# Router path of a core's own tiles first, output projection begun beside the last expert pieces

**Profile.** How to read it: one execution, slowest core, us unless ns; L and a number is a source line. 1 busy time by engine, 2 the same in 40 slices (tenths; PEclk the granted TensorE clock), 3 DMA queues, 4 the chain that set the end, 5 groups by cost and what they waited for, 6 DMA issues and landing times.

```text
span 2681.8 us, 39780 instructions; the slowest of 8 cores (2602.0 to 2681.8 us)
## 1 busy us (share of the span) xinstructions
PE 2146.1 (80%) x12867; PEld 1206.5 (45%) x12867; DVE 953.7 (36%) x2025; ACT 974.2 (36%) x1930; POOL 577.9 (22%) x677
## 2 busy tenths in 40 slices
PE   1238889988998889888988899888988798976744
PEld 1225446444554446444644465445644464442311
DVE  4723342424233422333143324242334224421436
ACT  3313443434334443434243434443344324441000
POOL 0041222222222122212222222222222222221000
PEclk9759999999999999999998999999989999988877
DMA  8732999998999899999999999999898989999687
GB/s 276 148 71 49 179 177 175 161 182 160 177 168 178 164 178 171 172 174 169 165 179 176 157 172 173 182 170 179 165 175 168 184 149 179 180 177 306 175 253 217
DMA packets 112965, 470.10 MB, mean 175 GB/s; under 512 B 52848, under 2 KB 57200, under 8 KB 83056
## 3 DMA queue, kind: packets, MB, share of 16 engines
q0 software_dynamic: 95248, 386.26, 81.0%
q1 hardware_dynamic: 16240, 80.06, 8.6%
q10 hardware_dynamic: 1280, 1.25, 0.1%
HBM read 1373.41 MB, written 84.08 MB: 543 GB/s over the span
## 4 chain that ended last, share of the span: by engine, by line
PE 58%; DMA 26%; issue 6%; DVE 5%; ACT 3%; DVEq 1%; ACTq 1%; POOL 1%; another core or an unknown queue 0%; SPq 0%; POOLq 0%
DMA ring<-wall,widx 19%; PE PM L499 19%; PE PA L421 11%; PE PM L521 10%; PE PA L389 8%; PE PA L467 3%; DMA wring<-watt 3%; DMA xn_scr<-xn_tmp 2%; DMA attn_out<-ao_scr 2%; PE PM L478 1%; DVE resid L956 1%; PE PA L439 1%; PE PA L454 1%; PE PA L441 1%; PE PA L397 1%
## 5 line engine op out<-in xcount | busy, mean ns | idle before, releaser
L499 PE MATMUL PM<-ring,xT 128*128 128x384 bf16 x4096 | 762.9, 344 | 141.8 <-DMA ring<-wall,widx 138.8
L499 PEld LDWEIGHTS PM<-ring,xT 128*128 128x128 bf16 x4096 | 411.7, 102 | 453.8 <-issue 221.2
L521 PE MATMUL PM<-ring,hT 128*128 128x512 bf16 x1536 | 381.5, 402 | 81.8 <-DMA ring<-wall,widx 39.8
L421 PE MATMUL PA<-xnT,wring 128*128 128x512 bf16 x1536 | 347.6, 379 | 0.0
L1029 POOL DMA_INDIRECT ring<-wall,widx x192 | 197.1, 1027 | 691.1 <-PE PM L499 331.0
L619 ACT ACTIVATE sl<-gs 128x192 f32<-128x192 f32 x256 | 92.9, 363 | 674.6 <-DVE gs L921 659.1
L1024 POOL DMA_DIRECT2D ring<-wall x190 | 107.2, 564 | 810.4 <-PE PM L499 497.0
L521 PEld LDWEIGHTS PM<-ring,hT 128*128 128x128 bf16 x1536 | 152.9, 102 | 280.2 <-issue 131.4
L921 DVE TENSOR_SCALAR gs<-PM 128x192 f32<-128x192 f32 x256 | 91.3, 357 | 497.9 <-PE PM L499 489.4
L389 PE MATMUL PA<-wring,xnT 128*128 128x256 bf16 x2048 | 241.1, 276 | 28.3 <-issue 26.8
L928 DVE TENSOR_TENSOR gs<-gs,sl 128x192 f32<-128x192 f32 x256 | 91.7, 358 | 416.8 <-ACT sl L623 378.0
(11 more groups left out here) (121 smaller groups left out, 1915.8 us busy)
## 6 DMA issues: line engine op xcount, KB each, us to landing
ring<-wall POOLq DMA_DIRECT2D x190, 1536.0 KB
wring<-watt POOLq DMA_DIRECT2D x64, 512.0 KB
y4b<-y_scr SPq DMA_DIRECT2D x16, 2048.0 KB, 18.1
xstage<-x_tiles SPq DMA_DIRECT2D x16, 1024.0 KB, 16.2
resid<-x_tiles SPq DMA_DIRECT2D x1, 8192.0 KB, 31.0
out<-resid SPq DMA_DIRECT2D x16, 512.0 KB, 11.4
xn_scr<-xn_tmp SPq DMA_DIRECT2D x8, 512.0 KB, 10.9
ao_scr<-atst SPq DMA_DIRECT2D x32, 128.0 KB
```

What stands on the lines that cost most here:

```text
L421: mm = tensor.matmul(out=PA[bank][:], lhsT=wring[w % NW][:, k * HD:(k + 1) * HD], rhs=xcols(k, tg * 512, 512), start=(k == 0), stop=(k == ...
L499: mm = tensor.matmul(out=PM[bank][:, 0:384], lhsT=xT[b % 2][:, k * P:(k + 1) * P], rhs=buf[:, k * 384:(k + 1) * 384], start=(k == 0), stop ...
L521: mm = tensor.matmul(out=PM[bank][:], lhsT=hT[:, j * P:(j + 1) * P], rhs=buf[:, j * 1024 + c * 512: j * 1024 + (c + 1) * 512], start=(j == ...
```

**Starting point.**

| what | before |
|---|---|
| median of the runs | 2674.97 us |
| the profiled execution's own time | 2683.41 us |
| span of its slowest core (core 3) | 2681.8 us |
| span of its fastest core (core 6) | 2602.0 us |
| TensorE (PE) busy, share | 2146.1 us, 80% |
| VectorE, ScalarE, GpSimd busy | 953.7, 974.2, 577.9 us |
| first expert matmul of core 3 starts | 250.08 us |
| last down projection matmuls start | 2454.91 us |
| first output projection matmul starts | 2471.17 us |
| chain that ended last, by engine | PE 58%, DMA 26%, issue 6%, DVE 5% |
| DMA: moved, mean rate | 470.10 MB, 175 GB/s |

**Reference program.**

```python
xn = layernorm(x)
# attention: 16 heads of 128, causal, rope and rms norm on q and k
qkv = einsum('btc,oc->bto', xn, W_qkv)
q, k = rms_norm(rope(q)), rms_norm(rope(k))
attn = softmax(where(causal, q @ k.T / sqrt(128), -1e9)) @ v
attn_out = einsum('btc,oc->bto', attn, W_o)
# experts: top 4 of 32 per token, weights renormalised
w, idx = top_k(softmax(xn @ gate), 4)
g, u = split(einsum('TD,EDF->TEF', xn, gate_up_proj))
ffn = sum_e router[e] * einsum('TEF,EFD->TED', u * silu(g), down_proj)
out = x + attn_out + ffn
```

**Patch.** Three parts.

At the start, the input stage has 7 buffers of 8 KB per partition instead of 9, placed so that ring buffers 0 to 2 and two weight buffers are free from the start; the normalised tiles have 4 buffers instead of 2, and ScalarE's queue stores them; the small tables move from the SyncE to the ScalarE queue. ScalarE evacuates both transposed halves of tiles 8 to 15. VectorE does the layer norm of tiles 12 to 15 before it works out the places of the routing table (route_places), not after. Three ring pieces are loaded once tile 7 has landed, instead of after tiles 11, 12 and 14 are normalised.

In the schedule, all attention steps are spread over the expert steps before the last 22 (TX not counted), instead of the last 8, and each of the last 8 expert steps is followed by one of the first 8 output projection steps.

At the end, the 16 pieces of W_o use eleven buffers: the four old ones and seven in the upper part of the ring, filled once the last block has begun its down projection. The expert results come through three buffers instead of four, the SyncE queue only reads them, and the ScalarE queue writes the output. VectorE takes up two sums for every three W steps from the second column group on, instead of one sum with every W step of the second and fourth groups.

```diff
-NX = 9
+NX = 7
-SPARE = 8
+SPARE = 22
 def schedule():
-    att, exp = attention_steps(), expert_steps()
-    slots = [i for i, st in enumerate(exp) if st[0] != "TX"][:-SPARE]
+    att, exp, wo = attention_steps(), expert_steps(), output_steps()
+    every = [i for i, st in enumerate(exp) if st[0] != "TX"]
+    slots, ends = every[:-SPARE], every[-NT:]
...
+        if i in ends:
+            out.append(wo[ends.index(i)])
     assert pos == len(att)
-    return out + output_steps()
+    return out + wo[NT:]
...
+    y4b = [at(f"y4b{i}", [P, 2 * D], F32, off) for i, off in enumerate((RING, RING + 16384, M0))]
+    wend = [at(f"wend{i}", [P, 2048], BF16, RING + 32768 + i * 4096) for i in range(7)]
+    xstage = [at(f"xstage{i}", [P, D], F32, off) for i, off in enumerate(
+        (M0, M0 + 8192, AT, AT + 25600, RING + 36864, RING + 45056, RING + 53248))]
+    xn_tmp = [at(f"xn_tmp{i}", [P, D], BF16, off) for i, off in enumerate(
+        (M0 + 16384, M0 + 20480, WR + 8192, WR + 12288))]
...
+    def ln_evac_act(i, half):
+        return i >= NT or (half == 1 and i % 2 == 1)
+    def wo_buffer(j):
+        if j % 11 < 4:
+            return wring[j % 11], w_in[j % 11], w_count(48 + j % 11 + 4 * (j // 11))
+        return wend[j % 11 - 4], we_in[j % 11 - 4], 16 * (j // 11 + 1)
...
     def run_scalar(scalar):
...
-                if i >= 2:
-                    bank, n = MU["LN", i - 2, 1]
+                if i >= 4:
+                    bank, n = MU["LN", i - 4, 1]
...
+                if i < NT:
+                    scalar.wait_ge(ln_out, i + 1)
+                    scalar.dma_start(out=xn_d[i * P:(i + 1) * P, :], in_=xn_tmp[i % 4][:]).then_inc(xs_st[i % 4], 16)
...
+        for s in range(2 * NT):
+            half, tb = s // NT, s % NT
+            scalar.wait_ge(cmb_dve, s + 1)
+            a_read(scalar, "W", 2 * half, tb)
+            a_read(scalar, "W", 2 * half + 1, tb)
+            scalar.dma_start(out=out_d[tb][:, half * 1024:(half + 1) * 1024],
+                             in_=resid[:, tb * D + half * 1024:tb * D + (half + 1) * 1024]).then_inc(out_st, 16)
...
     def run_vector(vector):
-        for i in range(13):
+        for i in range(12):
             dve_ln(vector, i)
         route_top4(vector)
-        dve_ln(vector, 13)
+        for i in range(12, NTS):
+            dve_ln(vector, i)
         route_places(vector)
-        for i in range(14, NTS + 2):
-            dve_ln(vector, i)
...
-                if u % 2:
-                    dve_sum(vector, (u // 2) * NT + v)
+                if u > 0:
+                    upto = (u * NT + v + 1 - NT) * 2 // 3
+                    for s in range(sums, upto):
+                        dve_sum(vector, s)
+                    sums = upto
...
     def run_gpsimd(gpsimd):
-        gpsimd.wait_ge(x_in[12 - NX], 16 * 2)
+        gpsimd.wait_ge(x_in[7 % NX], 16 * 2)
         load_w(gpsimd, 0)
         load_w(gpsimd, 1)
+        for n in range(3):
             load_piece(gpsimd, n)
+        gpsimd.wait_ge(ln_out, 13)
+        load_piece(gpsimd, 3)
+        gpsimd.wait_ge(ln_out, 14)
+        load_piece(gpsimd, 4)
...
+        for half in range(2):
+            bank, n = MU["LN", NTS - 1, half]
+            gpsimd.wait_ge(m_full[bank], n + 1)
+        load_w(gpsimd, 2)
+        load_w(gpsimd, 3)
...
+                if kind == "W" and v == NT - 1 and u < 2:
+                    a_filled(gpsimd, kind, u, v)
+                    for j in range(4 * u + 11, min(4 * u + 15, 16)):
+                        load_wo(gpsimd, j)
...
+                if (kind, u, v) == ("DN", NB - 1, 0):
+                    for j in range(4, 11):
+                        load_wo(gpsimd, j)
```

More of the change, by code:

```diff
@@ L95, in schedule @@
         out.append(st)
-        if st[0] != "TX" and i <= slots[-1]:
+        if i in slots:
             upto = LEAD + -(-(slots.index(i) + 1) * (len(att) - LEAD) // len(slots))
@@ L209, in build_nc @@
     sl = [at(f"sl{i}", [P, 192], F32, M0 + 26624 + i * 768) for i in range(2)]
-    y4b = [at(f"y4b{i}", [P, 2 * D], F32, RING + i * 16384 if i < 3 else M0) for i in range(4)]
-    xstage = [at(f"xstage{i}", [P, D], F32, RING + i * 8192 if i < 7 else M0 + (i - 7) * 8192) for i in range(NX)]
-    xn_tmp = [at("xn_tmp0", [P, D], BF16, M0 + 16384), at("xn_tmp1", [P, D], BF16, M0 + 20480)]
+    y4b = [at(f"y4b{i}", [P, 2 * D], F32, off) for i, off in enumerate((RING, RING + 16384, M0))]
[4 more added lines that the diff above has]
+        (M0 + 16384, M0 + 20480, WR + 8192, WR + 12288))]
     lnst = [at(f"lnst{i}", [P, 24], F32, C0 + i * 96) for i in range(2)]
@@ L271, in build_nc @@
     ln_out = sem("ln_out")
-    xs_st = [sem("xs_st0"), sem("xs_st1")]
+    xs_st = [sem(f"xs_st{i}") for i in range(4)]
     gate_in = sem("gate_in")
@@ L305, in build_nc @@
     y_sc = [sem("y_sc0"), sem("y_sc1")]
-    y4_in = [sem(f"y4_in{i}") for i in range(4)]
+    y4_in = [sem(f"y4_in{i}") for i in range(3)]
+    we_in = [sem(f"we_in{i}") for i in range(7)]
     cmb_dve = sem("cmb_dve")
@@ L354, in pe_ln @@
                 tr = tensor.transpose(out=PMb[bank][:, k * P:(k + 1) * P],
-                                      in_=xn_tmp[i % 2][:, (8 * half + k) * P:(8 * half + k + 1) * P],
+                                      in_=xn_tmp[i % 4][:, (8 * half + k) * P:(8 * half + k + 1) * P],
                                       identity=identb[:])
@@ L463, in pe_w @@
         for c in range(H):
-            w = w_piece("W", og, c // 4)
+            buf, landed, count = wo_buffer(4 * og + c // 4)
             if tb == 0 and c % 4 == 0:
-                tensor.wait_ge(w_in[w % NW], w_count(w))
+                tensor.wait_ge(landed, count)
             mm = tensor.matmul(out=PA[bank][:], lhsT=attn_out[:, c * TOWN + tb * P: c * TOWN + (tb + 1) * P],
-                               rhs=wring[w % NW][:, (c % 4) * 512:(c % 4 + 1) * 512],
+                               rhs=buf[:, (c % 4) * 512:(c % 4 + 1) * 512],
                                start=(c == 0), stop=(c == H - 1))
@@ L533, in run_tensor @@
                 pe_logits(tensor)
-            if i == 12:
+            if i == 11:
                 tensor.wait_ge(c_const, 16 * 4)
@@ L633, in run_scalar @@
     def run_scalar(scalar):
-        scalar.dma_start(out=identb[:], in_=constb_d[0]).then_inc(c_id, 16)
-        scalar.dma_start(out=fconst[:], in_=fconst_d[:]).then_inc(c_fc, 16)
         scalar.dma_start(out=trib[:], in_=constb_d[3]).then_inc(c_const, 16)
@@ L640, in run_scalar @@
                          in_=mask_d[:].rearrange("j p t -> p j t")).then_inc(c_const, 16)
+        scalar.dma_start(out=rtc[:], in_=rtc_d[:]).then_inc(rt_in, 16)
+        scalar.dma_start(out=pay[:], in_=tokc_d[:]).then_inc(rt_in, 16)
+        scalar.dma_start(out=tab_d[:], in_=tab0_d[:]).then_inc(tab_pre, 16)
         scalar.wait_ge(c_fc, 16)
@@ L650, in run_scalar @@
                 scalar.activation(out=row[:, 4:5], in_=row[:, 2:3], func=AF.Copy, scale=row[:, 3:4])
-                if i >= 2:
-                    bank, n = MU["LN", i - 2, 1]
+                if i >= 4:
+                    bank, n = MU["LN", i - 4, 1]
                     scalar.wait_ge(m_full[bank], n + 1)
-                    if i - 2 < NT:
-                        scalar.wait_ge(xs_st[i % 2], 16 * ((i - 2) // 2 + 1))
+                    if i - 4 < NT:
+                        scalar.wait_ge(xs_st[i % 4], 16 * ((i - 4) // 4 + 1))
                 scalar.drain()
-                scalar.activation(out=xn_tmp[i % 2][:], in_=xstage[i % NX][:], func=AF.Identity,
+                scalar.activation(out=xn_tmp[i % 4][:], in_=xstage[i % NX][:], func=AF.Identity,
                                   bias=row[:, 4:5], scale=row[:, 3:4]).then_inc(ln_out, 1)
+                if i < NT:
+                    scalar.wait_ge(ln_out, i + 1)
+                    scalar.dma_start(out=xn_d[i * P:(i + 1) * P, :], in_=xn_tmp[i % 4][:]).then_inc(xs_st[i % 4], 16)
                 if i == NTS - 2:
@@ L661, in run_scalar @@
                     scalar.dma_start(out=rope[:, TSEQ:2 * TSEQ], in_=rope_d[1]).then_inc(c_rope, 16)
[L662 to L666, removed]
+            for half in range(2):
+                if i >= 1 and ln_evac_act(i - 1, half):
+                    bank, n = MU["LN", i - 1, half]
+                    scalar.wait_ge(m_full[bank], n + 1)
+                    scalar.copy(out=x_half(half, i - 1), in_=half_in(bank)).then_inc(m_free[bank], 1)
+            if i == 11:
                 scalar.wait_ge(rt_sub, 1)
@@ L696, in run_scalar @@
                 act_dn(scalar, u, v)
+        for s in range(2 * NT):
[5 more added lines that the diff above has]
+                             in_=resid[:, tb * D + half * 1024:tb * D + (half + 1) * 1024]).then_inc(out_st, 16)
+        scalar.wait_ge(out_st, 16 * 2 * NT)
     def v3(t, n=32):
@@ L864, in dve_ln @@
         if i >= 2:
[L865 to L868, removed]
+            for half in range(2):
+                if not ln_evac_act(i - 2, half):
```

(74 more changed lines are left out.)

**Forecast.** The prediction took the long middle as nearly DMA-bound and what is left of the tail as bounded by the DMA. Its sum was 2675 + 10 - 47 - 40, about 2598; it said 2595 us, range 2550 to 2635.

**After the run.** Change in run time: -1.0%.

The changed kernel takes 2653.47 us (median of 10 runs) and the kernel before 2680.86 us (10 runs): ratio 0.9899, 95% interval 0.9871 to 0.9926, so 1.0% faster, where about 80 us (3%) were forecast. Some executions take 1 to 8% longer with a lower granted clock on one die (here one of 2733.98 us): the medians include them, the ratios and intervals leave them out.

The account below looks back on a forecast made before the run.

Parts of the forecast that it names:

- 37 us (47 less 10 for the middle): End and schedule: 47 us gained in the tail, less 10 us of TensorE work added before the last slots.
- The middle is bound by DMA and does not mind denser attention; 10 us allowed.: Long middle: DMA 0.95 busy, so attention in 3% fewer slots costs little; 10 us of added TensorE work allowed.
- The tail falls from 212 to 155 us.: Tail from 2470 us: bounded by DMA, about 161 us of full traffic, some 15 us of weights moved ahead; 155 us.
- 10 us because attn_out and resid delay the last pieces, and nothing for the output projection steps beside them.: Last expert pieces: attn_out and resid loading beside them cost 10 us; eight of 32 W steps run there without charge.
- 20 us were allowed in all: Before the tail: 10 us for added TensorE work and 10 us for last pieces delayed by attn_out and resid.
- The experts start 40 us earlier.: Start: four buffers remove most of ScalarE's 40.6 us store wait; first expert step about 40 us earlier, shifting everything behind.
- The strongest way to the other side: Middle and start: TensorE paces the middle, early weight loads delay the routing table, both gains lost; near 2690 us.

**Why the forecast had the direction and not the size.**

The main cause of the outcome: the gain of 1.0% is the new start's, and the new schedule and the new end together gave nothing. With the old start put back and all else as changed, the kernel took 0.9991 of the time before (interval 0.9963 to 1.0019); the changed kernel took 0.9899 on the first chip and 0.9914 on a third. The new start gave 21 to 25 us of the 40 forecast, because it helped one die only (cores 0 to 3 are one die, 4 to 7 the other): on a second chip the experts began 18 us earlier with it on the late die and no earlier on the other. The end and the schedule gave nothing of their 37 us (47 less 10 for the middle) because the kernel is bound by its DMA traffic for most of its span, and what it saved behind the last expert step (52 us) it took ahead of that step (48 us from the first expert step to the last).

The forecast and what each die did on the first chip, in us (the sum is the mean span of the die's cores; cores 0 to 3 held the slowest core before):

| | forecast | cores 0-3 | cores 4-7 |
|---|---|---|---|
| first expert matmul | -40 | -16 | +4 |
| from there to the last down projection | +20 | +42 | +54 |
| behind it | -57 | -53 | -49 |
| sum | -77 | -27 | +9 |

- **The middle is bound by DMA and does not mind denser attention; 10 us allowed.** As forecast: the DMA share from 300 to 2300 us is 0.97 before and 0.96 after on core 0, TensorE stays below it, and attention ended 61 us earlier. By 2300 us the kernel had done about 9 expert matmuls fewer than before (5284 against 5292 a core), 3 us at their pace of 2.6 per us, although it had begun 6 us earlier.

- **The tail falls from 212 to 155 us.** Right: it fell from 212 to 160 us on the average of the cores. The estimate (212 us at a DMA share of 0.76, or 161 us, less some 15 us of weights moved ahead, and a margin) was the way to size it.

- **10 us because attn_out and resid delay the last pieces, and nothing for the output projection steps beside them.** This step failed, and it is the one that took the end's gain. The last down projection came 42 us later, although the experts began 6 us earlier on average, so the delay was 48 us where 20 us were allowed in all.

  The larger part is the traffic: 12 MB read ahead of the last pieces do not come free. Against the kernel before, a core was about 9 expert matmuls behind at 2300 us, 21 at 2350 us and 72 at 2400 us, the last about 27 us of work, and no output projection step had run by then. In this stretch resid and attn_out were being read: attn_out took 86.7 us to land instead of 44.3 us and resid 57.3 instead of 31.0 us, and the pieces waited (one wait of 32.8 us in the chain). With attention spread as before and all 32 output projection steps behind the experts, the way from the first expert step to the last was 33 us shorter than with the packed attention and the same 32 steps behind (the two on different chips), the tail was 23 us longer, and no difference in time could be seen (0.9846, 0.9723 to 0.9969, against 0.9853 and 0.9836 in two timings). So this trade came out near even. The Trainium skill, page "DMA: Bandwidth & Descriptors", section "SWDGE vs HWDGE vs iDMA", says that transfers issued by GpSimd and those of the SyncE and ScalarE queues run on the same 16 engines, each of which takes turns between its queues; the longer landings here agree with that.

  The other part is TensorE's. Seven of the eight output projection steps stand ahead of the last down projection, at 3.45 us each, 24 us. The prediction counted these steps as work taken out of the tail and did not ask what they push back: the 16 loads of expert results can start only behind that last step, and the tail is full of DMA traffic, so TensorE time saved there buys little, while on core 2 the DMA engines stood nearly idle (share 0.11) from 2450 to 2475 us. With all 32 steps behind the experts, run beside the changed kernel on one chip, the kernel took 0.9836 of the time before (0.9785 to 0.9888) instead of 0.9914 (0.9881 to 0.9947). In the profiles, 13 of the 24 us came back ahead of the last down projection and the tail grew by 7 us. These 6 us do not account for the whole 0.8%: part of it is an earlier start of the experts on the late die, by 9 us in the profiles, which this edit does not touch.

- **The experts start 40 us earlier.** This step failed by more than half: 16 us earlier on cores 0 to 3 and 4 us later on cores 4 to 7. The term came from adding up a wait (40.6 us of ScalarE for stores) and from seeing TensorE idle at 175 to 200 us. The wait did vanish and V began 24 us earlier. But that TensorE was idle there was not free room, it was a limit: on one die TensorE creeps through V while GpSimd issues the 32 indirect writes, 23 to 27 us of "issue" per core before and 28 to 34 us after, so starting V earlier put more of it under those writes. On the other die the new order loads attention weight pieces 2 and 3 behind those writes, and TensorE waits 23 to 26 us for them before the first Q step. With only these two loads moved ahead, the experts on that die began 19 us earlier, and the kernel's time stayed (0.9899 against 0.9914): the creeping die is the late one.

- **The strongest way to the other side**, that packed attention would make TensorE pace the middle and the early weight loads delay the routing table, did not happen: TensorE was not more of a limit in the middle, and the first indirect write came 6 to 14 us earlier on cores 0 to 3, not later.

What stays open: why TensorE creeps on one die only, how much of the 0.8% belongs to the eight output projection steps, and which of the other parts of the end (eleven buffers, stores on the ScalarE queue, order of the sums) is worth what. Denser attention and the early reads of resid and attn_out were only ever changed together. A kernel with only the new start was not tried.

**What to carry to other kernels.**

Where DMA queues are at work for nine tenths of the span, the time is their work plus their idle time. Judge a move by the idle time it removes and by what it holds back from being issued, not by the wait that it takes out of the chain: work of TensorE put ahead of the last step on which a DMA-bound tail depends can hold the whole tail back (here by about 13 of its 24 us), and a load issued earlier beside others that are needed first takes from them (here about 30 us of delay for 23 us of tail). When a cause acts on one die only, read the first and last starts on all cores before sizing a gain at the start, since the later die sets the time.

**What the hardware showed that was not expected.**

While GpSimd issued 32 indirect DMA writes, 1.28 us apart, with a DMA share near 0, TensorE's matmuls fell from one per 0.13 us to as slow as one per 2.8 to 3.5 us, the idle time put down to "issue". It happened on one die only, cores 0 to 3 on the first chip and 4 to 7 on the other two, and cost 22 to 46 us a core. In the kernel before, core 4 of the undisturbed die did its V steps beside the same writes with 1.7 us of such waits on its weight loads.

With the writes placed earlier, so that they fell on the end of the layer norm, the matmuls kept their pace (16 transposes in 1.86 us), and it was ScalarE on the same die that stood still, for 24 to 30 us a core, before copies of transposes that had long been done. So it is not a matter of TensorE or of matmuls alone. No run here shows the mechanism.
